# Attention's value products behind every fourth score product, up weights loaded in its last steps, and a new order in two normalisation fronts

**Trace summary.** How to read it: one execution, slowest core, us unless ns; L and a number is a source line. 1 busy time by engine, 2 the same in 40 slices (tenths; PEclk the granted TensorE clock), 3 DMA queues, 4 the chain that set the end, 5 groups by cost and what they waited for, 6 DMA issues and landing times. The chain is left out here.

```text
span 1360.3 us, 19491 instructions
## 1 busy us (share of the span) xinstructions
PE 1028.2 (76%) x5153; PEld 609.4 (45%) x5153; DVE 1000.7 (74%) x1953; ACT 723.2 (53%) x1456; POOL 425.1 (31%) x494
## 2 busy tenths in 40 slices
PE   5478878762879950538999999999999854989920
PEld 2122222221668840524545555455555342877720
DVE  4799999977867767727777877777777247757746
ACT  5766455348335533313766767667676576334422
POOL 0176666653044436230010010101100072034444
PEclk9789999995769985776999999999999875999965
DMA  2030000014014452051100000000000011014424
GB/s 78 16 74 1 0 0 0 1 55 154 6 33 138 135 180 87 1 134 29 24 16 23 15 15 23 15 23 15 15 23 17 28 46 62 1 53 140 140 93 127
DMA packets 60512, 69.37 MB, mean 51 GB/s; under 512 B 9708, under 2 KB 50274, under 8 KB 60450
## 3 DMA queue, kind: packets, MB, share of 16 engines
q1 hardware_dynamic: 51570, 47.57, 12.1%
q0 software_dynamic: 7584, 20.72, 5.2%
q10 hardware_dynamic: 1296, 0.31, 0.1%
HBM read 39.48 MB, written 20.71 MB: 44 GB/s over the span
## 5 line engine op out<-in xcount | busy, mean ns | idle before, releaser
L2015 DVE TENSOR_REDUCE mx<-PS 128x1 f32<-128x512 f32 x512 | 326.5, 684 | 117.5 <-PE PS L1893 114.9
L1992 ACT ACTIVATE probs<-PS 128x512 f32<-128x512 f32 x512 | 277.9, 603 | 132.7 <-PE PS L1902 129.3
L1902 PE MATMUL PS<-qT_max,kT 128*128 128x512 f32 x512 | 224.1, 444 | 2.9 <-ACT qT_max L1982 0.7
L1893 PE MATMUL PS<-kT,qT 128*128 128x512 f32 x512 | 197.4, 412 | 15.2 <-issue 15.0
L807 POOL TENSOR_TENSOR hC<-h,Cb 128x1024 f32<-128x1024 f32 x64 | 150.5, 2353 | 73.8 <-DVE h L784 72.4
L1902 PEld LDWEIGHTS PS<-qT_max,kT 128*128 128x128 f32 x512 | 96.1, 189 | 134.9 <-ACT probs L1992 113.2
L1913 PE MATMUL PS<-probs,v_rows 128*32 128x512 f32 x1024 | 137.2, 608 | 13.8 <-DVE o L2038 13.1
L676 PE MATMUL PS<-hC,ident 128*128 128x512 f32 x256 | 129.4, 629 | 22.3 <-POOL hC L807 21.9
L784 DVE TENSOR_TENSOR_SCAN h<-dA,PS 128x1024 f32<-128x1024 f32 x64 | 145.5, 2275 | 0.0
L1893 PEld LDWEIGHTS PS<-kT,qT 128*128 128x128 f32 x512 | 98.5, 194 | 38.5 <-issue 15.5
L1499 POOL MEMSET q_rows<- 128x32 f32 x30 | 3.8, 128 | 343.9 <-PE PS L1860 343.9
(11 more groups left out here) (376 smaller groups left out, 2036.6 us busy)
## 6 DMA issues: line engine op xcount, KB each, us to landing
kT<-k_turned SPq DMA_DIRECT2D x128, 64.0 KB, 2.0
ys_silu<-ty_silu SPq DMA_DIRECT2D x47, 128.0 KB, 1.7
ys_gelu<-ty_gelu SPq DMA_DIRECT2D x47, 128.0 KB, 1.7
w_lo_raw<-in_L_ffn_w SPq DMA_DIRECT2D x1, 2816.0 KB
w_lo_raw<-in_L_ffn_w SPq DMA_DIRECT2D x2, 1408.0 KB, 7.9
X<-in_L_attn_x SPq DMA_DIRECT2D x4, 512.0 KB, 7.8
x_silu<-X SPq DMA_DIRECT2D x1, 2048.0 KB, 7.5
xs_silu<-YN SPq DMA_DIRECT2D x1, 2048.0 KB, 7.5
```

The costliest lines, as they stand in the source:

```text
L1893: pe.matmul(PS[:, (NX * p + c) % MB, :], QT[:, p, i * P:(i + 1) * P], KT[:, p, h, :], start=True, stop=True).then_inc(s_ps.handle, 1)
L1902: pe.matmul(PS[:, SB0 + (NX * p + n) % SB, :], KT[:, p, h, k * P:(k + 1) * P], QM[:, p, :], start=True, stop=True)\
L1992: act.activation(PT[:, (TB * p + k) % PB_, h, :], PS[:, SB0 + (NX * p + n) % SB, :], ACT.Exp, scale=float(HD) ** -0.5).then_inc(p_ready.ha ...
L2015: dve.tensor_reduce(mx[:, p, c:c + 1], PS[:, (NX * p + c) % MB, :], AX.X, ALU.max).then_inc(max_done.handle, 1)
```

**Old kernel.**

| | us |
|---|---|
| median of 3 runs | 1361.09 (1360.83 to 1362.45) |
| profiled execution, its own time | 1362.12 |
| its span | 1360.3 |
| TensorE busy | 1028.2 (76%) |
| VectorE busy | 1000.7 (74%) |
| ScalarE busy | 723.2 (53%) |
| GpSimd busy | 425.1 (31%) |
| mean granted TensorE clock | 0.878 |

**Reference program.**

```python
def _L0_attn_ref(x, W_xproj, b_xproj, W_dt, b_dt, A_log):      # selective scan
    proj = x @ W_xproj.T + b_xproj
    dt_r, Bm, Cm = jnp.split(proj, [dr, dr + n], axis=-1)
    dt = jax.nn.softplus(dt_r @ W_dt.T + b_dt)
    ...

def _L1_attn_ref(x, Wq, Wk, Wv, Wo):      # 32 heads of width 8, 8 key heads
    q, k, v = ...                         # projections, heads split
    q, k = _apply_rope(q, k, s)
    qg = q.reshape(b, N_KV, N_GROUPS, s, HEAD_DIM)
    scores = jnp.einsum('bkgqd,bkld->bkgql', qg, k) * SCALE
    attn = jax.nn.softmax(scores, axis=-1)
    out = jnp.einsum('bkgql,bkld->bkgqd', attn, v)
    ...
    return jnp.einsum('bsd,ed->bse', out, Wo)

x = x + _layernorm(_L0_attn_ref(_layernorm(x), ...))   # scan
x = x + _layernorm(_L0_ffn_ref(_layernorm(x), ...))    # sparse experts, silu
x = x + _layernorm(_L1_attn_ref(_layernorm(x), ...))   # attention
x = x + _layernorm(_L1_ffn_ref(_layernorm(x), ...))    # sparse experts, gelu
```

**Modification.** Scan front: the bias and `A_log` loads get a semaphore of their own, TensorE waits for the three weight loads alone, and ScalarE takes the root and the normalisation of block 2 ahead of the first projection's copies (VectorE scales block 2 ahead of the statistics of block 3). Attention's front: in each round ScalarE copies the turned rows of block n - 2 first; VectorE takes the low parts of n - 2 and the scale of y ahead of the statistics of x. Attention: the value groups stand behind products 3, 7, 11 and 15 (before: 3, 10, 12 and 14); the turned output goes to bank 7 at the end of a group's second step, and the values of a new group wait for the copy out of bank 6, not for the normalised output; VectorE copies out one maximum earlier and normalises at the end of that second step. The up weights of the last block are loaded by SyncE behind the key placements of the last three steps, where before they stood ahead of all placements; steps 0 and 1, where before step 0, stand ahead of the loop.

```diff
--- before.py
+++ after.py
@@ -363,7 +363,7 @@
             e = sb(s1, "e", [P, KD, T])
             lg = sb(s1, "lg", [P, KD, T])
             x_in = [sem(f"x_in{q}") for q in range(NB)]
-            ident_in, consts_in, weights_in = sem("ident_in"), sem("consts_in"), sem("weights_in")
+            ident_in, consts_in, weights_in, biases_in = sem("ident_in"), sem("consts_in"), sem("weights_in"), sem("biases_in")
             wT_ps, wT_copied, proj, dtr_ready = sem("wT_ps"), sem("wT_copied"), sem("proj"), sem("dtr_ready")
             stack_hi, bcf_ready, stack_low, z_ps = sem("stack_hi"), sem("bcf_ready"), sem("stack_low"), sem("z_ps")
             abs_ready, relu_act, relu_dve, e_ready = sem("abs_ready"), sem("relu_act"), sem("relu_dve"), sem("e_ready")
@@ -435,7 +435,7 @@
                         ins.then_inc(z_ps.handle, 1)
 
                     eng.wait_ge(ident_in.handle, ident_in.at(16))
-                    eng.wait_ge(weights_in.handle, weights_in.at(16 * 9))
+                    eng.wait_ge(weights_in.handle, weights_in.at(16 * 3))
                     for k in range(KD):
                         pe.transpose(PS[:, 6, k * P:(k + 1) * P], wx_raw[:, k * P:(k + 1) * P], ident[:, :])
                         pe.transpose(PS[:, 6, (2 + k) * P:(3 + k) * P], wdt_raw[:, k, :], ident[:, :])
@@ -460,11 +460,11 @@
                     eng.dma_start(wx_raw[:, :], wxp[0:DR, :]).then_inc(weights_in.handle, 16)
                     eng.dma_start(wbc_raw[:, :], wxp[DR:DR + 2 * NS, :]).then_inc(weights_in.handle, 16)
                     eng.dma_start(wdt_raw[:, :, :], a["L0_attn_W_dt"].rearrange("(k p) r -> p k r", p=P)).then_inc(weights_in.handle, 16)
-                    eng.dma_start(bx[:, :], bxp[0:DR, :]).then_inc(weights_in.handle, 16)
+                    eng.dma_start(bx[:, :], bxp[0:DR, :]).then_inc(biases_in.handle, 16)
                     for g in range(3):
-                        eng.dma_start(bbc[g * SLOT:(g + 1) * SLOT, :], bxp[DR:DR + 2 * NS, :]).then_inc(weights_in.handle, 16)
-                    eng.dma_start(bdt[:, :], a["L0_attn_b_dt"].rearrange("(k p) -> p k", p=P), allow_slow_non_contiguous=True).then_inc(weights_in.handle, 16)
-                    eng.dma_start(Aneg[:, :, :], a["L0_attn_A_log"].rearrange("(k p) n -> p k n", p=P)).then_inc(weights_in.handle, 16)
+                        eng.dma_start(bbc[g * SLOT:(g + 1) * SLOT, :], bxp[DR:DR + 2 * NS, :]).then_inc(biases_in.handle, 16)
+                    eng.dma_start(bdt[:, :], a["L0_attn_b_dt"].rearrange("(k p) -> p k", p=P), allow_slow_non_contiguous=True).then_inc(biases_in.handle, 16)
+                    eng.dma_start(Aneg[:, :, :], a["L0_attn_A_log"].rearrange("(k p) n -> p k n", p=P)).then_inc(biases_in.handle, 16)
 
                     def root(q):
                         tiles = slice(q * TB, (q + 1) * TB)
@@ -506,15 +506,15 @@
                     root(1)
                     turned(0)
                     normal(1)
-                    eng.wait_ge(weights_in.handle, weights_in.at(16 * 9))
+                    root(2)
+                    normal(2)
+                    eng.wait_ge(biases_in.handle, biases_in.at(16 * 6))
                     projected(0)
-                    root(2)
+                    root(3)
                     turned(1)
-                    normal(2)
-                    root(3)
+                    normal(3)
                     widened(0)
                     turned(2)
-                    normal(3)
                     projected(1)
                     exponent(0)
                     widened(1)
@@ -593,8 +593,8 @@
                         ins = dve.tensor_copy(wbc[:, k, :].rearrange("p (g n) -> p g n", g=3),
                                               PS[:, 7, k * 2 * NS:(k + 1) * 2 * NS].unsqueeze(1).to_broadcast([P, 3, 2 * NS]))
                     ins.then_inc(wT_copied.handle, 1)
+                    scales(2)
                     stats(3)
-                    scales(2)
                     scales(3)
                     positive(0)
                     eng.wait_ge(consts_in.handle, consts_in.at(32))
@@ -1539,10 +1539,10 @@
             def two_banked(n):
                 return PS[:, n % 4, :].rearrange("p (i k q) -> p i k q", i=2, k=KD)
 
-            def groups(eng, y, x, turned, last):
+            def groups(eng, turned, y, x, last):
 
                 for n in range(NB + 3):
-                    for what, q in ((y, n), (x, n - 1), (turned, n - 2), (last, n - 3)):
+                    for what, q in ((turned, n - 2), (y, n), (x, n - 1), (last, n - 3)):
                         if 0 <= q < NB:
                             what(eng, q)
 
@@ -1657,7 +1657,7 @@
                             for it in range(len(BUILD_AFTER)):
                                 first_rows_hi(it)
 
-                    groups(eng, y, x, turned, values)
+                    groups(eng, turned, y, x, values)
 
                 @block.vector
                 def _(eng):
@@ -1736,15 +1736,15 @@
 
                         if n < NB:
                             y(eng, n)
+                        if 0 <= n - 2 < NB:
+                            low_parts(n - 2)
+                        if n < NB:
+                            y_scale(n)
                         if 0 <= n - 1 < NB:
                             x(eng, n - 1)
                         some(1)
-                        if n < NB:
-                            y_scale(n)
                         if 0 <= n - 1 < NB:
                             x_scale(n - 1)
-                        if 0 <= n - 2 < NB:
-                            low_parts(n - 2)
                         some(1)
                         if n < NB:
                             residual(n)
@@ -1784,11 +1784,12 @@
             def all_steps(eng, step):
 
                 step(0, 0, 0)
-                rounds = (NSTEPS - 3) // NU
+                step(1, 1, 0)
+                rounds = (NSTEPS - 4) // NU
                 with eng.Fori(0, rounds) as r:
-                    for p in range(1, NU + 1):
+                    for p in range(2, NU + 2):
                         step(r * NU + p, p % NU, r + p // NU)
-                for it in range(rounds * NU + 1, NSTEPS):
+                for it in range(rounds * NU + 2, NSTEPS):
                     step(it, it % NU, it // NU)
 
             def group_size(grp):
@@ -1804,20 +1805,6 @@
                 return not isinstance(it, int) or 0 <= it + ahead < NSTEPS
 
             with nc.Block() as block:
-
-                @block.sync
-                def _(eng):
-                    for c, src in enumerate(("g", "w1")):
-                        h = slice(c * P, (c + 1) * P)
-
-                        def rows_of(kind, k, e0, e1):
-                            return a[f"L1_ffn_{kind}{src}"][e0:e1, k * P:(k + 1) * P, :].rearrange("e p f -> p e f")
-
-                        eng.dma_start(UR0[:, 0:NE, h], rows_of("r", 0, 0, NE)).then_inc(w_early.handle, 16)
-                        eng.dma_start(UR0[:, NE:E1, h], rows_of("s", 0, 0, SH)).then_inc(w_early.handle, 16)
-                        eng.dma_start(UR1[:, :, h], rows_of("r", 1, 0, R1)).then_inc(w_early.handle, 16)
-                        eng.dma_start(UR2[:, 0:NE - R1, h], rows_of("r", 1, R1, NE)).then_inc(w_early.handle, 16)
-                        eng.dma_start(UR2[:, NE - R1:, h], rows_of("s", 1, 0, SH)).then_inc(w_early.handle, 16)
 
                 @block.gpsimd
                 def _(eng):
@@ -1839,11 +1826,32 @@
 
                 @block.sync
                 def _(eng):
+                    def up_weights():
+                        for k in range(KD):
+                            for c, src in enumerate(("g", "w1")):
+                                h = slice(c * P, (c + 1) * P)
+
+                                def rows_of(kind, e0, e1):
+                                    return a[f"L1_ffn_{kind}{src}"][e0:e1, k * P:(k + 1) * P, :].rearrange("e p f -> p e f")
+
+                                if k == 0:
+                                    yield UR0[:, 0:NE, h], rows_of("r", 0, NE)
+                                    yield UR0[:, NE:E1, h], rows_of("s", 0, SH)
+                                else:
+                                    yield UR1[:, :, h], rows_of("r", 0, R1)
+                                    yield UR2[:, 0:NE - R1, h], rows_of("r", R1, NE)
+                                    yield UR2[:, NE - R1:, h], rows_of("s", 0, SH)
+
+                    loads = list(up_weights())
+
                     def place(it, p, grp):
                         eng.wait_ge(k_ready.handle, k_ready.at(grp + 1))
                         eng.wait_ge(st_ps.handle, st_ps.at(NX * (it - NU + 1) + C_st))
                         for h in range(GQ):
                             eng.dma_start(KT[h * SLOT:(h + 1) * SLOT, p, h, :].bitcast(F32), KS[p * SLOT:(p + 1) * SLOT, :]).then_inc(k_placed[p].handle, 16)
+                        if isinstance(it, int) and it >= NSTEPS - 3:
```

(39 more changed lines are left out.)

**Outcome.** The kernel now needs 2.4% less time.

| | before | after |
|---|---|---|
| median, us | 1361.33 | 1328.27 (1327.29 to 1329.24, 4 runs) |
| span of the profiled execution, us | 1360.3 | 1326.2 |
| mean granted TensorE clock | 0.878 | 0.880 |

The ratio is 0.9756 (95% interval 0.9739 to 0.9773): 33.1 us less, where 45 were forecast, inside the stated range.

The account below looks back on a forecast made before the run. The prediction gave each of four changed places its own bound, with VectorE and ScalarE waiting for TensorE in the attention steps. Its terms, 13 + 20 + 9 + 3 = 45 us less, gave 1316 us, range 1298 to 1335.

Parts of the forecast that it names:

- The loads: Start of attention: without ten weight loads ahead of the first key placement on SyncE, 13 us less; nothing given back in last steps.
- The steps: Attention steps: 13.4 us each instead of 14.1, from removed waits for normalised output and part of the gaps; 20 us less.
- Attention's front: Front of attention: new order fills most of VectorE's waits for turned copies (11.4 us) and second square root (6.7); 9 us less.
- The scan front: Scan front: normalising block 2 goes where ScalarE waits 2.0 us for the first projection and again behind it; 3 us less.
- The other side: Attention: moved normalisation and weight loads ahead of key placements stall score products more than the removed waits; 1366 us, slower 0.02.

**Why the prediction was right in its direction, and a third too large.**

**The main causes, measured.** The kernel became 33.1 us faster (1361.33 to 1328.27 us), where 45 us were forecast. The largest part comes from taking the up-weight loads away from ahead of the key placements in SyncE's stream: with the loads put back in front and nothing else changed, the kernel took 1344.01 us, 15.7 us more (14.0 us in the traces of the kernels before and after). The second part is the attention steps, 12.6 us shorter in the traces (456.9 to 444.3 us from the first transposed product to the output projection). The reordered front of attention gave 5.3 us (1333.54 us with its old order).

**The loads (forecast 13 us, 14.0 in the trace, 15.7 by undoing): right, by the stated mechanism.** Before, the copy of the keys ran from 596.2 to 596.8 us and the first of their placements was issued at 609.6 us, because SyncE issued ten loads from 594.35 to 609.5 us, some of them taking 3 us each to issue. In the changed kernel the placement was issued at the end of the copy. That is 12.8 of the 14.0 us. The other 1.2 us came behind the issue: the first placement took 4.2 us to land behind the loads and 2.0 us without them, and the first score product started 5.2 and 4.0 us after it. The forecast took the 5.2 us over unchanged, and so came out 1 us low. A DMA issue thus holds up its engine. The Trainium skill says so in "Perfetto Trace Analysis", section "DMA Instruction — HWDGE (DVE, Sync)": the window that the profiler shows for such an instruction ends when the sequencer is free for the next one, while the data may still be moving. The trace agrees: ten issues took 15.2 us one behind the other, and the data were still moving when the placement was issued. The Trainium skill, in "DMA: Bandwidth & Descriptors", section "Issuing engines are not separate DMA queues", calls the sequencer's time "usually small relative to the DMA itself"; in this trace it was not small, 15.2 us of issuing against an estimated 16 us of transfer (4.7 MB at the 290 GB/s of this stretch). The forecast that the loads would cost nothing in the last three steps held: the last two whole steps took 12.7 and 11.1 us with the loads and without them, and the others agree to 0.03 us. Its share of 2.1 MB for each of these steps was right for the first alone; the other two have 1.2 and 1.3 MB, 4.7 MB in all.

**The steps (forecast 20 us, measured 12.6): this step missed, in size and in its reason.** The forecast took 13.4 us for every step, against 14.1 before (and counted 0.65 us for the difference, where its own figures give 0.7). Plain steps came in at 13.30 us (13.45 before), but each group of three also turns its keys (0.4 us more) and turns and normalises an output (1.13 us more), so that the average is 13.8 us. The output's part was the mistake: it stayed. The prediction counted the value products' wait for the normalised output, 11.1 us in 400 us, as removed, with "some of it paid back". All of it was paid back: with the value groups at their old places and the new output order, three steps took 42.3 us, as they had before any change. The wait only moved. VectorE normalises for 1.42 us exactly where the next step's maxima are due, the three score banks fill, and TensorE waits for a maximum: 0.59 us between its products, 1.01 us between its weight loads. When VectorE's multiplications there were done twice, which lengthened its stretch by 0.27 us, TensorE's wait grew by 0.26 us.

**Where the gain of the steps does come from.** The two parts of the edit work only together:

| three steps, us | old output order | new output order |
|---|---|---|
| value groups behind 3, 10, 12, 14 | 42.3 | 42.3 |
| value groups behind 3, 7, 11, 15 | 44.4 | 41.4 |

The left upper cell is the kernel before, which also has the old fronts and the loads ahead; these should not touch the cell, as the steps kept their lengths to 0.03 us when each of them was put back alone. Measured from the kernel before, even spacing with the new output order is worth 0.9 us for three steps, but only if the first group of values, now three products earlier, need not wait for the normalised output; if it must, the wait is up to 2.4 us and the whole kernel takes 1357.26 us. The new output order is worth nothing by itself and 3.0 us for three steps with the new places. Outside the steady groups another 4.2 us were saved in the first and the last steps even with the old places (456.9 to 452.7 us for all 32 steps). They come with the new output order, VectorE's earlier copy out of bank 6 and the second step taken out of the loop; which of these gave them was not separated.

**Attention's front (forecast 9 us, measured 4.5 in the traces and 5.3 by undoing): this term was mis-sized.** It was taken from VectorE's two waits, 11.4 and 6.7 us, as if filling them shortened the front by 9 of their 18.1 us. The square root's wait did go (6.7 to 0.5 us), but VectorE still waited 12.5 us for the turned copies: ScalarE copies v at the end of its round, TensorE's projections waited 21.5 us for these copies (1.4 us before), its turns stand behind them, and ScalarE's next turned copies wait for the turns (11.0 us, 2.7 before). The projections' waits for VectorE and ScalarE together only fell from 28.1 to 26.2 us. That this last order is what remains to be mended was read from the waits and not tried.

**The scan front (forecast 3 us): the front did better, the kernel got less.** The scan's first product started 5.2 us earlier after the change (64.16 to 58.98 us), yet attention's front began only 1.8 us earlier. The forecast took this term from ScalarE's wait of 2.0 us for the first projection. That wait did go, but TensorE's wait for its weight loads, which the forecast did not count, fell by more: from 12.5 us to 7.2 us. With the old scan front alone put back it was 12.2 us again, the scan's output products began 4.3 us later, and the keys were copied at the same 589.9 us. Five traces with the new scan front and the new front of attention have the keys copied between 588.8 and 591.2 us, so that at most some 2 us can have come through. The largest part was lost at the shared experts: from 380 to 390 us the granted clock was 0.66 of full speed before and 0.67 with the old scan front put back. In all six traces with the new one it was 0.50, which is the lower of the two levels all the way. Between the gather indices and the first expert result 2.4 us were lost (20.3 and 20.4 us with the old scan front, 22.7 to 22.9 us with the new one). The Trainium skill, "TensorE: Matmul & The Clock Gate", section "What's actually happening", has the throttled clock as the default that activity releases. The records agree as far as they go: from 370 to 380 us, ahead of the lower clock, TensorE was busy 5.9 us in the changed kernel, against 8.4 us before and 6.8 us with the old scan front put back. That the earlier start itself is what lowers the clock is argued from these figures and was not tried by itself, and that the clock would always take back this much is not shown; the medians with and without the old scan front, 1331.4 and 1328.27 us, have ranges that overlap.

**The sum.** In the traces 1.8 + 4.5 + 14.0 + 0.1 + 12.6 + 1.1 = 34.1 us. The terms are the stretches in order: up to attention's front, that front, the copied keys to the first score product, from there to the first transposed product, the 32 steps, and the rest. Of the 11 us between that and the forecast of 45, 7.4 lie in the steps, 4.5 in attention's front and 1.2 ahead of it; the loads gave 1.0 us more than forecast, and the stretches that no term named 1.2 us.

**The other side (1366 us) did not come.** It had the moved normalisation and the loads in the last steps stall the score products by more than the removed waits. The loads stalled nothing. The moved normalisation did stall the score products, but with the old places the step with the output cost the same 1.4 us over a plain one as before, and with the new places only 1.1 us.

**What to carry to other kernels.**

A wait that a reordering removes is not a gain until it is clear what the waiting engine meets next: find where the moved work lands on its own engine and what is due there. Two moves that each measure as nothing or as a loss can be a gain together, so a part that is judged by being undone should be judged with its partner named. And a small transfer that the critical path needs must not stand behind big loads in the same engine's instruction stream: their issue alone can take nearly as long as the data (here 15.2 us for 4.7 MB).

**Unexpected about the hardware.**

- The long issues were not those of the large loads. A load of 1024 or 896 KB was issued in 0.47 to 0.81 us, and the 128 KB load right behind it held SyncE for 2.17 to 3.04 us, 15.2 us for ten in a row; a placement of 64 KB took 0.6 us. In the changed kernel, which issues the same ten in three portions, the issues sum to 8.4 us instead of 14.6.
- The same 4.7 MB of loads, issued behind the last three attention steps' placements (984.9 to 1014.2 us), changed neither the steps' length (12.7 and 11.1 us both ways) nor the placements' median time to landing (2.0 us).
- The same shared-expert products found a granted clock of 0.66 or of 0.50 according to whether the scan ahead of them had started 4 to 5 us later or earlier: 0.50 in all six traces with the early start, 0.66 and 0.67 in the two with the late one.
